# One transformer layer on token ids: the attention sweep and the first microseconds in another order

**Profiler page.** One profiled execution on the slowest core, in us unless ns is written; L12 is line 12 of the kernel. 1 busy time (PEld: TensorE's weight loads), 2 busy tenths in 40 slices (PEclk: granted clock), 3 DMA queues, 4 the chain that ended last, 5 costly groups with the idle time before them and its releaser, 6 DMA issues.

```text
span 702.7 us, 28260 instructions
## 1 busy us (share of the span) xinstructions
PE 652.0 (93%) x9473; PEld 498.9 (71%) x9473; DVE 595.0 (85%) x1983; ACT 494.6 (70%) x1187; POOL 289.7 (41%) x571
## 2 busy tenths in 40 slices
PE   1689999999999999999998599999999999999996
PEld 0557777677776777767776477877778778777875
DVE  3477888888888888888875559999999999999997
ACT  0068888878888788887888557776666677666672
POOL 1344534434344343443436534444444444444420
PEclk9999999999999999999999769999999999999999
DMA  5211111111111111111100000000000000000001
GB/s 114 72 43 42 43 37 47 47 37 41 37 47 44 39 42 37 46 42 40 29 3 1 1 2 18 15 15 15 15 14 9 15 15 15 15 15 15 16 18 25
DMA packets 45410, 20.77 MB, mean 30 GB/s; under 512 B 40610, under 2 KB 41250, under 8 KB 45378
## 3 DMA queue, kind: packets, MB, share of 16 engines
q1 hardware_dynamic: 42914, 19.67, 11.0%
q10 hardware_dynamic: 2416, 0.55, 0.4%
q0 software_dynamic: 48, 0.13, 0.1%
HBM read 16.05 MB, written 4.29 MB: 29 GB/s over the span
## 4 chain that ended last, share of the span: by engine, by line
PE 70%; issue 9%; DVE 9%; ACT 5%; POOL 4%; DMA 1%; SPq 1%; DVEq 1%; ACTq 0%; POOLq 0%
PE psO L666 17%; PE psS L655 8%; PE psT L515 8%; PE psS L506 7%; PE psT L655 6%; PE psO L528 5%; PE psM L596 5%; ACT prob L741 4%; DVE xn L1111 3%; PE psM L679 3%; PE psM L540 3%; PE psM L552 2%; DVE nmax L910 2%; PE psM L576 2%; PE psM L585 2%
## 5 line engine op out<-in xcount | busy, mean ns | idle before, releaser
L741 ACT ACTIVATE prob<-psS,nmax 128x128 f32<-128x128 f32 x512 | 139.5, 383 | 20.3 <-DVE nmax L910 20.2
L666 PEld LDWEIGHTS psO<-w_sb,hT 128*64 128x64 f32 x4096 | 126.0, 139 | 16.5 <-issue 11.2
L666 PE MATMUL psO<-w_sb,hT 128*64 128x64 f32 x4096 | 134.8, 225 | 0.8 <-DVE prod L991 0.8
L813 ACT ACTIVATE hT<-psS,b_sb 128x512 f32<-128x512 f32 x128 | 81.0, 687 | 66.2 <-PE psS L655 66.0
L910 DVE TENSOR_REDUCE nmax<-psS 128x4 f32<-128x512 f32 x128 | 86.4, 677 | 19.4 <-PE psS L506 19.4
L528 PE MATMUL psO<-u,probT 128*64 128x65 f32 x2048 | 88.1, 228 | 11.0 <-ACT probT L749 5.5
L528 PEld LDWEIGHTS psO<-u,probT 128*64 128x64 f32 x2048 | 71.6, 138 | 33.9 <-issue 20.1
L1001 DVE TENSOR_REDUCE yout<-prod 128x64 f32<-128x576 f32 x128 | 95.3, 746 | 0.1
L991 DVE TENSOR_TENSOR prod<-psO,wfull 128x512 f32<-128x512 f32 x128 | 87.6, 685 | 3.2 <-PE psO L666 3.2
L749 ACT COPY probT<-psT 128x512 f32<-128x512 f32 x128 | 78.2, 611 | 16.1 <-PE psT L515 15.9
L515 PE MATMUL psT<-ident,prob 128*128 128x128 f32 x512 | 77.2, 283 | 6.2 <-ACT prob L741 3.0
(11 more groups left out here) (141 smaller groups left out, 1222.8 us busy)
## 6 DMA issues: line engine op xcount, KB each, us to landing
ids<-x_ids SPq DMA_DIRECT2D x32, 256.0 KB, 3.1
pe_rows<-table SPq DMA_DIRECT2D x128, 48.0 KB, 1.7
out<-yout SPq DMA_DIRECT2D x32, 128.0 KB, 2.0
qkv<-w_qkv SPq DMA_DIRECT2D x2, 192.0 KB, 3.6
w_f<-w ACTq DMA_DIRECT2D x2, 128.0 KB
w_sb<-w ACTq DMA_DIRECT2D x1, 256.0 KB
table<-emb_tab SPq DMA_DIRECT2D x1, 96.0 KB, 3.9
x_int<-x_ids SPq DMA_DIRECT2D x1, 64.0 KB, 1.9
```

Of the source, the lines that this page charges most:

```text
L666: last = pe.matmul(Y[b % 2][t:t + 64].rearrange("p (c e) -> p e c", e=E)[:, e, :], hT[r][:, e, tok + t:tok + t + 64], w2_sb[:, e, :], star ...
L741: last = act.activation(prob[q][:, 2 * p + r, :], S[r][:, (2 * q + p) * T:(2 * q + p + 1) * T], ACT.Exp, bias=nmax[r][:, q, p:p + 1])
L813: act.activation(hT[r][:, e, :], L[e % 4][:], ACT.Gelu, bias=b1_sb[:, e:e + 1]).then_inc(b_gelu, 1)
```

**Timings so far.**

| what | value |
|---|---|
| time, median of 3 runs | 703.59 us (702.13 to 704.79) |
| the profiled execution | 704.46 us, span 702.7 us |
| TensorE matmul busy | 652.0 us (93%) |
| VectorE busy | 595.0 us (85%) |
| ScalarE busy | 494.6 us (70%) |
| GpSimd busy | 289.7 us (41%) |
| granted TensorE clock, mean | 0.985 |
| chain that ended last | TensorE 70%, issue 9%, VectorE 9%, ScalarE 5%, GpSimd 4% |

**Computes.**

```python
def _L0_tok_ref(seq_inputs, emb_table, W_in, b_oah):
    A_in = _pos_graph(seq_inputs)           # equal ids, causal, known; columns divided by their sum
    pe = _get_pos_emb(seq_inputs, emb_table)
    nrm = jnp.sqrt(jnp.sum(pe * pe, axis=1, keepdims=True))
    pe = pe / jnp.maximum(nrm, EPS)
    h_n = jnp.einsum('bth,oh->bto', pe, W_in)
    return jnp.einsum('bji,bjh->bih', A_in, h_n) + b_oah

h = _L0_tok_ref(x, L0_tok_emb_table, L0_tok_W_in, L0_tok_b_oah)
h = h + _L0_attn_ref(_layernorm(h, axis=-1), L0_attn_w_qkv, L0_attn_w_out, L0_attn_b_out)
h = h + _L0_ffn_ref(_layernorm(h, axis=-1), ...)    # 8 experts, 2 chosen per token
return h
```

**Change tried.** On the sync queue the ids of groups 0 and 1 are loaded ahead of the table of embeddings and behind it; the attention weights are issued by ScalarE. On TensorE the gather stands ahead of the turn of the previous group's last sequence, the projection ahead of both weighings, and the second turn of the first pair and its weighings stand behind the second pair's dots. On VectorE the relation of one sequence is one call, and the four calls are spread over the step; the aggregate stands ahead of the maxima of the second pair; the relations of groups 0 and 1 are made before the sweep.

```diff
--- before.py
+++ after.py
@@ -280,32 +280,31 @@
             sp.dma_start(x_int[:], x).then_inc(s_ld_x, 16)
             sp.dma_start(emb_f[:], emb_ext.rearrange("(c p) n -> p c n", p=128)).then_inc(s_ld_emb, 16)
             sp.dma_start(emb0[:], emb_ext[T:T + 1, :]).then_inc(s_ld_emb, 16)
-            for d in range(2):
-                sp.dma_start(qkv[:, :, d, :], w_qkv.rearrange("(c e) d -> e c d", e=DH)).then_inc(s_ld_att, 16)
-            sp.dma_start(wo[:], w_out_t.rearrange("(h e) o -> e h o", e=DH)).then_inc(s_ld_att, 16)
-            sp.wait_ge(s_w_in_zero, 1)
-            for d in range(2):
-                sp.dma_start(w_in_diag[d * C:d * C + C, d], w_in_t).then_inc(s_ld_att, 16)
-            sp.dma_start(b_oah_bc[:], b_oah.partition_broadcast(128)).then_inc(s_ld_att, 16)
-            sp.dma_start(b_out_bc[:], b_out.partition_broadcast(128)).then_inc(s_ld_att, 16)
-
-            sp.wait_ge(s_emb, 1)
-            sp.dma_start(table.rearrange("(c p) n -> p c n", p=128), emb_tab[:]).then_inc(s_table, 16)
-            sp.wait_ge(s_table, 16)
-            sp.wait_ge(s_start, 1)
-
-            def step(k, par):
+            def load_ids(k, par):
 
                 ge(sp, s_rel, k - 1)
                 sp.dma_start(ids[par][:], ids_flat[bass.ds(k * GT, GT)].partition_broadcast(128)) \
                   .then_inc(s_ids[par], 16)
+
+            def load_rows(k, par):
 
                 ge(sp, pe_p1, k - 1)
                 for b in range(GB):
                     first = sp.value_load(start_i[0:1, bass.ds(k * GB + b, 1)], min_val=0, max_val=T)
                     sp.dma_start(pe_rows[par][:, b, :], table[bass.ds(first, T), :]).then_inc(s_rows[par], 16)
 
-            steps(step, 0, 2)
+            def step(k, par):
+                load_ids(k, par)
+                load_rows(k, par)
+
+            load_ids(0, 0)
+            sp.wait_ge(s_emb, 1)
+            sp.dma_start(table.rearrange("(c p) n -> p c n", p=128), emb_tab[:]).then_inc(s_table, 16)
+            load_ids(1, 1)
+            sp.wait_ge(s_table, 16)
+            sp.wait_ge(s_start, 1)
+            load_rows(0, 0)
+            load_rows(1, 1)
             looped(sp, step, (2, NG))
 
 
@@ -613,26 +612,24 @@
 
                 if live(a):
                     dots(2 * a, 0, par, a)
-                if live(a - 1):
-                    turn(4 * a - 1, 1)
                 if live(k):
                     gather(k, par)
                 if live(a - 1):
-                    weigh(2 * a - 1, 2, opp, a - 1)
+                    turn(4 * a - 1, 1)
                 if live(k - 1):
                     turn_normalised(k - 1, opp)
                 if live(k):
                     project(k, par)
                 if live(a - 1):
+                    weigh(2 * a - 1, 2, opp, a - 1)
                     weigh(2 * a - 1, 3, opp, a - 1)
                 if live(a):
                     turn(4 * a, 0)
-                    turn(4 * a + 1, 1)
                 if live(k - 1):
                     keys(k - 1, opp, live(k))
                 if live(a):
                     dots(2 * a + 1, 2, par, a)
-                if live(a):
+                    turn(4 * a + 1, 1)
                     weigh(2 * a, 0, par, a)
                     weigh(2 * a, 1, par, a)
                 if live(k - 1):
@@ -711,8 +708,14 @@
         def _(act):
 
             act.wait_ge(s_w_in_zero, 1)
+            for d in range(2):
+                act.dma_start(qkv[:, :, d, :], w_qkv.rearrange("(c e) d -> e c d", e=DH)).then_inc(s_ld_att, 16)
+            act.dma_start(wo[:], w_out_t.rearrange("(h e) o -> e h o", e=DH)).then_inc(s_ld_att, 16)
+            for d in range(2):
+                act.dma_start(w_in_diag[d * C:d * C + C, d], w_in_t).then_inc(s_ld_att, 16)
+            act.dma_start(b_oah_bc[:], b_oah.partition_broadcast(128)).then_inc(s_ld_att, 16)
+            act.dma_start(b_out_bc[:], b_out.partition_broadcast(128)).then_inc(s_ld_att, 16)
             act.activation(warm[:], minus_half[:, 0:1], ACT.Exp)
-
 
             act.wait_ge(s_table, 16)
             for d in range(2):
@@ -893,16 +896,15 @@
             dve.wait_ge(s_startf, 1)
             dve.tensor_copy(start_i[:], start_f[:]).then_inc(s_start, 1)
 
-            def relation(k, par, first):
-
-                if first == 0:
+            def relation(k, par, b):
+
+                if b == 0:
                     dve.wait_ge(s_ids[par], 8 * (k - par) + 16)
                     ge(dve, pe_o1, k - 1)
-                for b in range(first, first + 2):
-                    last = dve.scalar_tensor_tensor(rel[par][:, b, :], ids[par][:, b * T:b * T + T],
-                                                    key[:, bass.ds(k * GB + b, 1)], causal[:], ALU.is_equal, ALU.mult)
-                if first > 0:
-                    last.then_inc(s_rel, 1)
+                done = dve.scalar_tensor_tensor(rel[par][:, b, :], ids[par][:, b * T:b * T + T],
+                                                key[:, bass.ds(k * GB + b, 1)], causal[:], ALU.is_equal, ALU.mult)
+                if b == GB - 1:
+                    done.then_inc(s_rel, 1)
 
             def maxima(pair, r):
                 ge(dve, pe_dots, pair + 1)
@@ -1049,14 +1051,18 @@
 
             dve.wait_ge(s_causal, 1)
             dve.wait_ge(s_keyT, 3)
-            relation(0, 0, 0)
-            relation(0, 0, 2)
             dve.wait_ge(s_shifted, 16)
             dve.tensor_scalar(present[:], shifted[:], 0.0, None, ALU.not_equal).then_inc(s_present, 1)
+            relation(0, 0, 0)
+            relation(0, 0, 1)
             dve.wait_ge(s_presT, 1)
             dve.tensor_copy(presentT[:], PT[0][:, 0:2 * B].rearrange("p (c b) -> p c b", c=2)).then_inc(s_presT_sb, 1)
             dve.wait_ge(s_n0, 1)
             dve.tensor_scalar(n2[:], O[0][:, 0:B // 2], EPS_NRM ** 2, None, ALU.max).then_inc(s_n2, 1)
+            relation(0, 0, 2)
+            relation(0, 0, 3)
+            for b in range(GB):
+                relation(1, 1, b)
 
             dve.wait_ge(s_fixed, 1)
             dve.wait_ge(s_fold, 1)
@@ -1088,6 +1094,9 @@
                                                     b_oah_bc[:], ALU.mult, ALU.add)
                 last.then_inc(s_h, 1)
 
+            def statistics_ready(k):
+                dve.wait_ge(s_h, k + 1)
+
             def statistics(k, par):
                 for b in range(GB):
                     last = dve.bn_stats(halves[par][:, b, :], resid[:, bass.ds(k * GB + b, 1), :].rearrange("p o c -> p (o c)"))
@@ -1125,27 +1134,30 @@
                     scale_gathered(k, par)
                 if live(a):
                     maxima(2 * a, 1)
+                if live(k + 1) and not at(k, 0):
+                    relation(k + 1, opp, 0)
                 if live(k):
                     average(k, par)
                 if live(a - 1):
                     divide(2 * a - 1, 1)
                 if live(k):
-                    dve.wait_ge(s_h, k + 1)
-                if live(k + 1):
-                    relation(k + 1, opp, 0)
+                    statistics_ready(k)
+                if live(k + 1) and not at(k, 0):
+                    relation(k + 1, opp, 1)
                 if live(k):
                     statistics(k, par)
                     statistics_done(k)
+                if live(k + 1) and not at(k, 0):
+                    relation(k + 1, opp, 2)
+                if live(k):
+                    aggregate(k, par)
                 if at(k, 1):
                     split_expert_weights()
                 if live(a):
                     maxima(2 * a + 1, 0)
-                if live(k):
-                    aggregate(k, par)
-                if live(a):
                     maxima(2 * a + 1, 1)
-                if live(k + 1):
-                    relation(k + 1, opp, 2)
+                if live(k + 1) and not at(k, 0):
+                    relation(k + 1, opp, 3)
 
             def expert_step(k, par):
                 opp = 1 - par
```

**Outcome.** The kernel now needs 1.1% less time.

The changed kernel takes 696.86 us (median of 4 runs, 694.39 to 697.43) against 704.19 us before: ratio 0.9893, 95% interval 0.986 to 0.9926, 7.3 us or 1.1% faster. The profiled execution has a span of 694.9 us (before 702.7).

A forecast was written before the change was run, and what follows sets the result against it. It took a nearly full TensorE and its ping-pong with ScalarE to bound the sweep; 703.6 us plus 10.5 lost in the sweep minus 8 won at the start gave 706 us, range 698 to 713.

The forecast's parts named there:

- The start wins 8 us: Before the sweep: norms and folds end near 15.5 us, about 7.5 us sooner, plus 0.5 from group 1's relations leaving step 0.
- A step takes 11.4 us, 0.35 more: Attention sweep: the new order lengthens each step by 0.35 us to 11.4 us, or 10.5 us over 30 steps.
- The waits named for the new order: TensorE in a sweep step: one turn fewer runs before the keys, so it waits 0.35 us for xt.
- the 0.2 us that were to be regained: Sweep step: of 0.55 us slip behind the second turn, about 0.2 us come back from waits TensorE had there.
- The faster rival of the forecast: Sweep: TensorE's waits are shorter than counted, 11.15 us a step, 699 us; faster by over 0.5% was given 0.25.
- At most 0.43 us a step can be won: Sweep: TensorE is busy 10.61 of 11.04 us a step, so at most 0.43 us, 13 us over 30 steps.
- The 0.6 us counted for the gather: TensorE in a sweep step: the gather, now ahead of the turn at 184.00, makes that turn slip by about 0.6 us.
- VectorE's lead wins nothing: Sweep: the earlier aggregate lets VectorE lead by up to a microsecond, which wins nothing.
- The new TensorE order costs: Sweep: gather ahead of the turn and second turn behind the dots make a step 0.35 us longer.

**Why the prediction was wrong.**

The forecast was 706 us, the sum of 703.6, 10.5 us lost in the sweep and 8 won at the start, with a range of 698 to 713. Measured: 696.86 us, 7.3 faster. The main cause of the outcome is the start: the new start put alone into the kernel before takes 695.64 us, a ratio of 0.9888 (0.9864 to 0.9911), all that the change gives, and in the changed kernel the first dots (scores of query and key, with which the attention sweep begins) run at 33.6 us instead of 40.2. The new orders of the sweep without the new start give 0.9974 (0.9958 to 0.9991).

- **The start wins 8 us, since norms and folds waited behind the ids.** Right in mechanism, a little large: 6.6 us in the changed kernel. The first gather ran at 16.99, where 15.5 was forecast. The folds (of the attention weights into one matrix) end 7.4 us behind the flags of presence, from which the norms are made, in both kernels (15.76 to 23.13 before, 9.42 to 16.81 after), and the flags' data came no sooner than 9.42. Nor did the rows land by 15.5: with the new start alone the flags were made at 8.21, and the gather waited 0.89 us for the rows and ran at 16.50. With only VectorE's relations moved behind the norms, and no load moved, the first dots came 4.5 us sooner.
- **A step takes 11.4 us, 0.35 more.** This is the step that failed. It takes 11.01 us against 11.03, so 10.5 us of loss never came. The waits named for the new order are there: TensorE waits 0.27 us for xt (0.35 forecast). But three stretches of the loop were counted too long. From the gather to the turn of probabilities behind it went 0.47 us instead of about 0.6, and xt (ScalarE's copy of the turned x) ended 5.44 us behind the first pair's dots and not 5.67; from there to the second turn of probabilities 1.97 us instead of 2.1; from that turn to its copy by ScalarE 0.69 instead of 0.75. So the copy of the second turn started 8.10 us behind the dots, not 8.52. In the old order it started 7.94 us behind them (182.93 to 190.87), so it slipped by 0.16 us, where 0.58 was forecast; the 0.2 us that were to be regained behind it were regained (0.18), and the step came out even. The faster rival of the forecast, waits shorter than counted and 11.15 us a step, had the direction of this, and was still too slow.
- **At most 0.43 us a step can be won, TensorE being full.** As a bound it held, the shortest steady step measured being 10.76 us, and it led astray, because it was taken to mean that nearly all else was work. In the old order a part of each step, between gather and weighing (0.30 us in the step read), was a wait for VectorE's division, since the weighing overwrites the PSUM bank that the division reads. The profile put the idle time there down to "issue", and more than half of the wait lay inside the gather's recorded 0.53 us, while the chain of waits named the normalising (xn) and the division (rden, onorm). The 0.6 us counted for the gather held this wait, which is in part why the new order looked costlier than it is: there the weighing stands behind the projection, where the division is long done.
- **VectorE's lead wins nothing.** Nearly true next to the new TensorE order, as forecast: there a sweep takes 346.0 us with the old VectorE order and 345.4 with the new. With the old TensorE order the new VectorE order takes the sweep from 346.6 to 338.3 us, and the kernel to 0.9846 (0.9821 to 0.9871).
- **The new TensorE order costs.** Against the kernel before, as forecast, it does not: put in alone it gives 0.9973 (0.9956 to 0.9991) and a step of 11.01 us. Next to the new VectorE order it does: with TensorE's order put back, the changed kernel took 688.95 us instead of 696.86, and a step 10.76 us instead of 11.01. Either reordering takes away the wait for the division; the one on TensorE brings its own waits in its place.

The Trainium skill's "Perfetto Trace Analysis", section "Identifying the Most-Contended Engine", says that matmul busy share is not a good measure of how close TensorE is to roofline, as pipelined instructions look smaller in the trace. This case agrees that the share misleads, though here instructions look longer, not smaller: the gather is recorded at 0.53 us where the weighing can follow its start after 0.36. So 10.61 busy of 11.04 us hid 0.27 us a step that could be won, and the new orders cut the sweep's busy time by 5.6 us and its length by 0.5. The same page's "Optimization Strategy" tells the reader to find the gaps on the engine in question, the semaphores waited for, and the instruction that updates them; here that is the division.

**What to carry to other kernels.**

A gap that a profile calls "issue" in front of an instruction with several waits is to be traced through each semaphore, the release of its output buffer among them, before the time is booked as work. Two reorderings that each relieve one wait of the same step need not add up: here the new VectorE order and the new TensorE order shortened the sweep by 8.3 and 0.6 us alone and by 1.2 together, so such edits are timed apart before they are kept together. At the start of a kernel, an in-order engine should first do what its earliest data allow: two calls moved on VectorE gave 4.5 of 6.6 us.

**What the hardware showed that was not expected.**

With ids and weights issued earlier, other loads landed later. In the first 20 us the median from issue to landing rose from 3.9 to 4.7 us for the table and from 3.6 to 4.5 us for the attention weights, and the flags were made at 9.42 us, in two other kernels with these loads at 8.21 and 9.24, against 7.85 with the loads in the old order and VectorE free to make them. So part of what the earlier issue won was given back; that the loads slow one another is the likely reason, and no run here takes one of them away to show it.

The stretch behind the sweep is not the same in kernels whose code there is equal. By the view of stretches, in the changed kernel (granted clock third from the end):

```profile
390.00:400.00 10.00, 6.94 (x41) 4.67 (x37) 3.90 (x13) 5.34 (x9) 5.94 (x13) 0.67 0.00 0
400.00:410.00 10.00, 9.65 (x102) 6.92 (x102) 7.00 (x24) 5.76 (x11) 4.02 (x9) 0.71 0.01 2
```

and in the kernel with the new start alone, whose last dots run within half a microsecond of that (380.2 and 379.7 us):

```profile
390.00:400.00 10.00, 7.05 (x45) 5.05 (x43) 3.89 (x13) 5.33 (x9) 6.00 (x13) 0.71 0.00 0
400.00:410.00 10.00, 9.66 (x168) 7.63 (x168) 9.14 (x32) 7.79 (x16) 5.04 (x10) 1.00 0.01 2
```

TensorE had idle time in the handover between the sweeps, and the clock fell from its upper to its lower level (2.4 to 1.2 GHz). In one execution it is back for all of 400 to 410, in the other for less than half; the rest of the span is 312.0 and 315.2 us. A few microseconds of a single profile can thus be the clock's, which is why the parts above are read by the first and last dots.

The medians carry this too. In nineteen runs of the kernel before, those with a mean granted clock of 0.982 took 704.5 to 705.2 us, those at 0.987 took 702.9 to 703.4, and the one at 0.991 took 701.35. The four runs with the new VectorE order alone all lie between 0.987 and 0.991; at equal clock they are 7.9 us (at 0.987) to 8.9 us (at 0.991) faster, not the 10.6 us of the medians.
